# Attention on one core: every key tile weighed in split precision, with part of the rounding moved to transfers

**Profiler page.** The page is one execution under the profiler, slowest core; times in us unless marked ns, Lnnn a source line. Parts: engine busy times, 40 slices in busy tenths (PEclk is TensorE's granted clock), DMA queues, the critical chain, the costliest instruction groups (busy, mean ns, idle before and its releaser), DMA issues. The chain is left out here.

```text
span 2731.4 us, 42753 instructions
## 1 busy us (share of the span) xinstructions
PE 2548.1 (93%) x11776; PEld 1687.2 (62%) x11776; DVE 1678.2 (61%) x2978; ACT 1300.0 (48%) x2688; POOL 357.2 (13%) x305
## 2 busy tenths in 40 slices
PE   7699999999599999999999999999999989998999
PEld 5587777777455555555555554545455547876887
DVE  6722222222278787877788787878787854435544
ACT  2211111111067777777777777767677772102010
POOL 5300000000011111111111111111111113211211
PEclk9899999999789999999999999999999999997999
DMA  5534333333513121313131212213131102112000
GB/s 168 173 103 132 132 132 132 117 123 106 134 37 72 39 70 36 72 36 73 37 73 37 65 45 55 55 38 72 38 72 37 36 23 94 46 38 94 39 31 39
DMA packets 70197, 201.42 MB, mean 74 GB/s; under 512 B 10460, under 2 KB 27868, under 8 KB 63708
## 3 DMA queue, kind: packets, MB, share of 16 engines
q1 hardware_dynamic: 62952, 174.90, 22.8%
q0 software_dynamic: 7040, 24.12, 3.1%
HBM read 122.15 MB, written 76.32 MB: 73 GB/s over the span
## 5 line engine op out<-in xcount | busy, mean ns | idle before, releaser
L916 ACT ACTIVATE pt<-p_t 128x512 f32<-128x512 f32 (+3 forms) x1280 | 671.9, 531 | 374.3 <-PE p_t L1028 203.0
L806 DVE TENSOR_REDUCE top<-p_s 128x1 f32<-128x1024 f32 (+7 forms) x768 | 693.4, 911 | 224.7 <-PE p_s L984 130.6
L1028 PE MATMUL p_t<-qs,ks 100*128 100x512 f32 (+3 forms) x1280 | 513.6, 403 | 19.8 <-issue 17.4
L928 ACT ACTIVATE pt_h<-pt 128x512 fp32r<-128x512 f32 (+1 forms) x896 | 520.9, 581 | 0.1
L866 DVE TENSOR_TENSOR pt_l<-pt,pt_h 128x512 fp32r<-128x512 f32 (+1 forms) x768 | 466.9, 618 | 72.1 <-ACT pt_h L928 69.5
L981 PE MATMUL p_s<-ks,qs 100*128 100x512 f32 (+3 forms) x1280 | 416.2, 395 | 41.3 <-DMA qs<-rows_scratch 24.3
L1028 PEld LDWEIGHTS p_t<-qs,ks 100*128 100x128 f32 x1280 | 242.8, 190 | 338.5 <-ACT pt L916 169.1
L792 POOL TENSOR_TENSOR pt_l<-pt,pt_h 128x512 fp32r<-128x512 f32 x128 | 182.6, 1427 | 1331.8 <-ACT pt_h L928 1079.4
L1048 PE MATMUL p_o<-pt_h,vs 128*65 128x512 f32 (+1 forms) x896 | 354.8, 396 | 0.0
L1050 PE MATMUL p_o<-pt_l,vs 128*65 128x512 f32 (+1 forms) x896 | 333.3, 372 | 0.0
L99 PE MATMUL p_y<-xh,wq_h 128*128 128x512 f32 x768 | 306.5, 399 | 28.2 <-DVE y L511 18.6
(11 more groups left out here) (158 smaller groups left out, 3068.1 us busy)
## 6 DMA issues: line engine op xcount, KB each, us to landing
v_scratch<-v_out SPq DMA_DIRECT2D x32, 784.0 KB, 3.6
vs<-v_scratch SPq DMA_DIRECT2D x32, 784.0 KB
qs<-qh_scratch SPq DMA_DIRECT2D x64, 256.0 KB
ks<-kh_scratch SPq DMA_DIRECT2D x64, 256.0 KB
wq_raw<-in_w_qkv POOLq DMA_DIRECT2D x24, 512.0 KB, 4.2
h_scratch<-w_row SPq DMA_DIRECT2D x16, 512.0 KB, 4.2
qh_scratch<-y_h SPq DMA_DIRECT2D x32, 256.0 KB, 2.8
ql_scratch<-y_l SPq DMA_DIRECT2D x32, 256.0 KB, 3.3
```

The source lines that it names most:

```text
L806: dve.tensor_reduce(top[:, t, c // CHUNK:c // CHUNK + 1], p_s[buf][:, 0:width], AX_X, ALU.max).then_inc(item_used, 1)
L916: act.activation(pt[s % plan.RAW][:, c:], p_t[s % 2][:, c:], ACT.Exp).then_inc(exp_done, 1)
L928: act.activation(pt_h[r][:, c:], pt[s % plan.RAW][:, c:], ACT.Copy).then_inc(high_made, 1)
L1028: last = pe.matmul(p_t[s % 2][:, c:], ks[b][0:KR, k * P:(k + 1) * P], qs[b][0:KR, g * HALF + c:(g + 1) * HALF], start=True, stop=(k < QG * g))
```

**Starting point.**

| | before |
|---|---|
| time, median of 3 runs | 2736.94 us (2711.03 to 2765.02) |
| profiled execution, its own time | 2733.09 us |
| span | 2731.4 us |
| TensorE busy | 2548.1 us (93%) |
| VectorE busy | 1678.2 us (61%) |
| ScalarE busy | 1300.0 us (48%) |
| GpSimd busy | 357.2 us (13%) |
| whole products into `p_o` (L1053) | 768 instructions, 322.1 us |
| split products into `p_o` (L1048, L1050) | 896 each, 354.8 and 333.3 us |
| high halves (L928), low halves (L866, L792) | 896; 768 on VectorE, 128 on GpSimd |

**Computes.**

```python
B, S, _ = hidden_states.shape              # 1, 2048; 32 heads of 32 columns
scores = jnp.einsum('bqhd,bkhd->bhqk', q, k) * SCALE
bias = slopes[:, None, None] * rel[None, :, :]      # rel = key position - query position
scores = jnp.where(causal[None, None], scores + bias[None], -jnp.inf)
attn = jax.nn.softmax(scores, axis=-1)
out = jnp.einsum('bhqk,bkhd->bqhd', attn, v).reshape(B, S, HIDDEN)
return out @ w_proj + b_proj
```

**Modification.** All 40 tiles are split, so the whole product is no longer made. ScalarE no longer copies `pt` for a high half; it takes the exponential a second time, from `p_t`, straight into `pt_h`, for 28 tiles. For the other 12 ("moved") GpSimd issues a transfer from `pt` to `pt_h` whose type change does the rounding. A score buffer is free only when the second exponential has read it. GpSimd subtracts 10 low halves a head (4 before), VectorE 30 (24 before); those of moved tiles are taken six slots after the tile instead of two. The products come 8 slots after the scores (6 before); `pt_h` has 10 buffers and `pt_l` 8 (7 and 7 before).

```diff
-    LAG = 6
+    LAG = 8
+    LATE = 6
+    MOVES = 4
     RAW = 10
-    RING = 7
+    RING = 10
+    LOWS = 8
...
-        whole = [i for i, (u, g, k) in enumerate(self.slots) if QG * g < k < QG * g + QG - 1 or (g, k) in ((3, 4), (3, 9), (2, 5), (1, 2))]
-        self.split = [i not in whole for i in range(n)]
-        self.low = [None if not x else "P" if i in (2, 11, 19, 29) else "D" for i, x in enumerate(self.split)]
+        self.split = [True] * n
+        self.low = [None if not x else "P" if i in (1, 4, 8, 11, 17, 21, 24, 28, 31, 37) else "D" for i, x in enumerate(self.split)]
+        self.moved = [i in (3, 6, 9, 12, 16, 19, 22, 25, 29, 32, 36, 39) for i in range(n)]
+        self.low = ["M" if x else self.low[i] for i, x in enumerate(self.moved)]
...
+        def scores_read(eng, h, s):
+
+            if plan.split[s] and not plan.moved[s]:
+                high_ready(eng, h, s)
+            else:
+                after(eng, exp_done, N * h + s + 1)
...
+            def move_high(h, s):
+
+                _, g, k = plan.slots[s]
+                c = masked_columns(g, k)
+                before = plan.ring_before(h, s)
+                after_plainly(pool, passed, pv_done, N * before[0] + before[1] + 1)
+                after_plainly(pool, passed, exp_done, N * h + s + 1)
+                pool.dma_start(pt_h[plan.ring(s)][:, c:], pt[s % plan.RAW][:, c:]
+                               ).then_inc(high_moved[sum(plan.moved[:s]) % plan.MOVES], 16)
...
-                    low(*back(h, s, 2, N))
+                    for by in (plan.LATE, 2):
+                        at = back(h, s, by, N)
+                        if plan.moved[at[1]] == (by == plan.LATE):
+                            low(*at)
...
                 act.activation(pt[s % plan.RAW][:, c:], p_t[s % 2][:, c:], ACT.Exp).then_inc(exp_done, 1)
-
-            def high(h, s):
...
-                act.activation(pt_h[r][:, c:], pt[s % plan.RAW][:, c:], ACT.Copy).then_inc(high_made, 1)
+                if plan.split[s] and not plan.moved[s]:
+                    r = plan.ring(s)
+                    before = plan.ring_before(h, s)
+                    after(act, pv_done, N * before[0] + before[1] + 1)
+                    act.activation(pt_h[r][:, c:], p_t[s % 2][:, c:], ACT.Exp).then_inc(high_made, 1)
...
-                    after(pe, exp_done, N * before[0] + before[1] + 1)
+                    scores_read(pe, *before)
```

More of the change, by code:

```diff
@@ L580, in __init__ @@
         assert max(t for t, _ in self.items) < n
-        whole = [i for i, (u, g, k) in enumerate(self.slots) if QG * g < k < QG * g + QG - 1 or (g, k) in ((3, 4), (3, 9), (2, 5), (1, 2))]
-        self.split = [i not in whole for i in range(n)]
-        assert sum(self.split) % self.RING == 0
-        self.low = [None if not x else "P" if i in (2, 11, 19, 29) else "D" for i, x in enumerate(self.split)]
+        self.split = [True] * n
+        assert sum(self.split) % self.RING == 0 and sum(self.split) % self.LOWS == 0
+        self.low = [None if not x else "P" if i in (1, 4, 8, 11, 17, 21, 24, 28, 31, 37) else "D" for i, x in enumerate(self.split)]
+        self.moved = [i in (3, 6, 9, 12, 16, 19, 22, 25, 29, 32, 36, 39) for i in range(n)]
+        assert sum(self.moved) % self.MOVES == 0 and all(self.split[i] and self.low[i] == "D" for i, x in enumerate(self.moved) if x)
+        self.low = ["M" if x else self.low[i] for i, x in enumerate(self.moved)]
     def pieces(self, u):
@@ L594, in width, with ring, ring_before @@
         return P * (QG * self.groups[x[1]] + x[2] + 1)
-    def ring(self, s):
-        return sum(self.split[:s]) % self.RING
-    def ring_before(self, h, s):
+    def ring(self, s, size=RING):
+        return sum(self.split[:s]) % size
+    def ring_before(self, h, s, size=RING):
         order = [i for i, x in enumerate(self.split) if x]
-        at = order.index(s) - self.RING
+        at = order.index(s) - size
         return (h, order[at]) if at >= 0 else (h - 1, order[at])
@@ L653, in phase_attention @@
     NI = len(plan.items)
-    NS = sum(plan.split)
+    NA = sum(plan.split) - sum(plan.moved)
+    NM = sum(plan.moved) // plan.MOVES
     assert NI % 2 == 0 and N % plan.RAW == 0 and N % 2 == 0 and NG % 2 == 0 and len(plan.ahead) % 2 == 0
@@ L676, in phase_attention @@
         pt_h = [sb(f"pt_h{k}", [P, HALF], F32R) for k in range(plan.RING)]
-        pt_l = [sb(f"pt_l{k}", [P, HALF], F32R) for k in range(plan.RING)]
+        pt_l = [sb(f"pt_l{k}", [P, HALF], F32R) for k in range(plan.LOWS)]
         ot = [sb(f"ot{k}", [VS, HALF]) for k in range(2)]
@@ L700, in phase_attention @@
         high_made = sem("high_made")
+        high_moved = [sem(f"high_moved{j}") for j in range(plan.MOVES)]
         low_p = sem("low_p")
         low_d = sem("low_d")
+        low_m = sem("low_m")
         pv_done = sem("pv_done")
@@ L719, in high_ready @@
         def high_ready(eng, h, s):
-            after(eng, high_made, NS * h + sum(plan.split[:s + 1]))
+            if plan.moved[s]:
+                m = sum(plan.moved[:s])
+                after(eng, high_moved[m % plan.MOVES], (h * NM + m // plan.MOVES) * 16 + 16)
+            else:
+                after(eng, high_made, NA * h + sum(plan.split[:s + 1]) - sum(plan.moved[:s + 1]))
         def low_ready(eng, h, s):
-            eng_low = {"P": low_p, "D": low_d}[plan.low[s]]
+            eng_low = {"P": low_p, "D": low_d, "M": low_m}[plan.low[s]]
             after(eng, eng_low, plan.low.count(plan.low[s]) * h + plan.low[:s + 1].count(plan.low[s]))
+        def scores_read(eng, h, s):
+            if plan.split[s] and not plan.moved[s]:
+                high_ready(eng, h, s)
+            else:
+                after(eng, exp_done, N * h + s + 1)
         def exists(h):
@@ L780, in _, with low @@
             pool.sem_inc(tables_made, 1)
+            passed = nc.alloc_semaphore("passed_pool")
+            def low(h, s):
+                _, g, k = plan.slots[s]
+                c = masked_columns(g, k)
+                r = plan.ring(s)
+                high_ready(pool, h, s)
+                before = plan.ring_before(h, s, plan.LOWS)
+                after(pool, pv_done, N * before[0] + before[1] + 1)
+                pool.tensor_tensor(pt_l[plan.ring(s, plan.LOWS)][:, c:], pt[s % plan.RAW][:, c:], wide(pt_h[r][:, c:]),
+                                   ALU.subtract).then_inc(low_p, 1)
+            def move_high(h, s):
+                _, g, k = plan.slots[s]
+                c = masked_columns(g, k)
+                before = plan.ring_before(h, s)
[3 more added lines that the diff above has]
+                               ).then_inc(high_moved[sum(plan.moved[:s]) % plan.MOVES], 16)
             def period(h, _):
                 for s in range(N):
[L784 to L792, removed]
+                    if plan.moved[s]:
+                        move_high(h, s)
+                    elif plan.low[s] == "P":
+                        low(h, s)
             heads(pool, period)
@@ L856, in low @@
             def low(h, s):
-                if not exists(h) or plan.low[s] != "D":
+                if not exists(h) or plan.low[s] not in ("D", "M"):
                     return
@@ L862, in low @@
                 r = plan.ring(s)
-                before = plan.ring_before(h, s)
+                before = plan.ring_before(h, s, plan.LOWS)
                 high_ready(dve, h, s)
                 after(dve, pv_done, N * before[0] + before[1] + 1)
-                dve.tensor_tensor(pt_l[r][:, c:], pt[s % plan.RAW][:, c:], wide(pt_h[r][:, c:]), ALU.subtract).then_inc(low_d, 1)
+                dve.tensor_tensor(pt_l[plan.ring(s, plan.LOWS)][:, c:], pt[s % plan.RAW][:, c:], wide(pt_h[r][:, c:]), ALU.subtract).then_inc({"D": low_d, "M": low_m}[plan.low[s]], 1)
             first = plan.period(-1)
@@ L896, in _ @@
             heads(dve, period)
-            for s in range(N - 2, N):
-                low(H - 1, s)
+            for s in range(N, N + plan.LATE):
+                for by in (plan.LATE, 2):
+                    if s - by < N and plan.moved[s - by] == (by == plan.LATE):
+                        low(H - 1, s - by)
             for i, (x, n, d) in enumerate(tail(plan)):
@@ L953, in period @@
                     exponentials(h, b, s)
-                    high(*back(h, s, 1, N))
                     for i, (t, x, n, _) in enumerate(items):
@@ L962, in _ @@
             heads(act, period)
-            high(H - 1, N - 1)
             for u in range(NG):
@@ L1049, in weigh @@
                     low_ready(pe, h, s)
-                    last = pe.matmul(p_o[u % 2][0:VS, c:], vs[b][:, k, 0:VS], pt_l[r][:, c:], start=False, stop=final)
+                    last = pe.matmul(p_o[u % 2][0:VS, c:], vs[b][:, k, 0:VS], pt_l[plan.ring(s, plan.LOWS)][:, c:], start=False, stop=final)
                 else:
```

**Forecast.** TensorE (about 41.7 us) and VectorE (40 us), waiting for each other, were to bound a head at 43.5 us, 3.0 less; over 32 heads 96 us, so 2,737 - 96 = 2,641, say 2,640 us, range 2,585 to 2,725.

**After the run.** Slower: a run takes 1.8% more time than it did.

| | before | after |
|---|---|---|
| time, median | 2749.69 us (4 runs, the three of above and one more) | 2773.44 us (4 runs, 2769.85 to 2775.7) |
| ratio | | 1.018, 95% interval 1.0095 to 1.0266 |
| span of the profiled execution | 2731.4 us | 2768.2 us |
| one head, 1000 to 2000 us of the span | 46.7 us | 47.9 us |

The change made the kernel slower; the forecast was 2,640 us. The ratio compares the fast runs: before, 2711.03 and 2736.94 us, while the two others lie over 1.5% above the fastest and count as slow. Whether the loss is over 2% stays open. Against two later sets of 13 runs of the kernel before, medians 2739.3 and 2736.74 us, it is 1.2 and 1.3%.

The account below looks back on a forecast made before the run.

Parts of the forecast that it names:

- TensorE's relief: TensorE in the attention: splitting the twelve whole tiles saves 4.8 us a head, leaving about 41.7 if nothing else bound.
- an allowance of 1.8 us: Each attention head: time above TensorE's 41.7 us, for two engines waiting for each other in order, making 43.5 us.
- VectorE term: VectorE in the attention: 37.1 us a head plus some 3 for six more low halves, 40 us.
- The step that failed: Rounding transfers of moved tiles: each has six slots, about 6 us, to complete.
- The way to the slower side: GpSimd's rounding transfers or issues much slower, VectorE stalled: 1.5 us more a head, 2,785 us; slower by over 2%: 0.09.
- 28 second exponentials for 28 copies: ScalarE, each head: second exponentials replace as many copies, no more work, but each holds a score buffer longer.

**Why the prediction was wrong.**

**The main cause is one late transfer a head.** All seven large loads of the head after next, 2.3 MB, are issued at one point of each head, within 3.7 us, and keep the DMA engines full for about 12 us. The change puts a rounding transfer on the path inside that stretch. Most transfers land in 2.3 us; this one took 9.5 in the median, up to 10.9, and VectorE wants it six slots after its tile, which was 6.5 us in the head looked at. TensorE and VectorE, which walk the tiles in order, then stood about 3 us in every head: 57 and 67 us of waiting in 1,000. With the same loads, all bytes kept, but issued one at a time over the head, the changed kernel took 2650.67 us instead of 2773.44, 0.9715 of the kernel before (0.9634 to 0.9795). With the loads cut to 16 columns it took 2652.86 us, and the same cut changed nothing in the kernel before (ratio 1.0011, 0.996 to 1.0063).

**TensorE's relief was read in the right direction and a little too small.** The prediction took 4.8 us of TensorE's work a head away, from the distance between starts (0.98 us for a whole tile, 0.48 for a split one). TensorE was busy 44.7 us a head before. With the loads and GpSimd's subtractions both cut to 16 columns, and TensorE 97% busy, it was 39.4, and a head took 40.7 us, below the 41.7 that the prediction gave TensorE alone.

**That the spread-out kernel met the forecast is in part luck.** With the burst spread out a head took 43.9 us, where 43.5 was forecast, and the kernel was within 11 us of 2,640. But the forecast got there with 41.7 us of TensorE and an allowance of 1.8 us, given without any working, for two engines that don't both stay full. The first was too high and the second stood in for a VectorE term that was too small. In the run VectorE set the pace, busy 96% of the time with 42.3 us of work a head, and with both cuts the two were 97% and 94% busy.

**The step that failed** is "a moved tile has six slots, about 6 us, for its transfer". It put the wait for the transfer at nothing; it was 3.2 us a head. No landing time stood beside those 6 us, only the time of the issue (0.53 us, read from transfers elsewhere in the program), and the step never asked what else is in the queues at that point of the head. The trace of before shows it: in the attention the DMA share is 0.23 on average, but 0.97 from 1511 to 1521 us and 0.01 shortly before and after. The average hid the only stretch that mattered. These rows are of the kernel before (us, PE, PEld, DVE, ACT, POOL, granted clock, DMA share, GB/s):

```profile
1500.00:1510.00 10.00, 9.91 (x47) 5.06 (x47) 6.90 (x12) 7.68 (x18) 1.36 (x1) 1.00 0.01 3
1511.00:1521.00 10.00, 10.00 (x47) 5.46 (x46) 9.43 (x15) 7.61 (x16) 1.30 (x1) 1.00 0.97 231
1522.00:1532.00 10.00, 9.88 (x52) 5.80 (x50) 9.19 (x16) 9.65 (x19) 1.47 (x1) 1.00 0.01 2
```

**The way to the slower side had the right effect and the wrong source.** It named rounding transfers, or their issue, that take much longer than plain ones, with GpSimd behind and VectorE stalled in order, and put that at 2,785 us. VectorE did stall in order. But the rounding transfers were not slow by themselves, 0.57 us to issue and 2.3 us to land, and GpSimd was not behind: it issued the late one in its slot.

**VectorE's term was too small.** The prediction had 40 us a head, from 0.68 us for a low half. It was 42.5, since the mean of a 512-column low half rose to 817 ns. Its cause is GpSimd's ten subtractions a head, four before: cut to 16 columns each, they left the low half at 684 ns and VectorE at 38.9 us a head, and the changed kernel at 2715.82 us, 58 us less. With the loads cut as well it took 2562.21 us, 91 us less than with the loads cut alone. In the traces of these kernels, of a subtraction of GpSimd's and one of VectorE's that overlap, the second to start waits until the first is nearly done. Before, 66 of GpSimd's 85 in 1,000 us began behind one of VectorE's, and GpSimd paid (1.43 us in the mean of all, against 1.27 when it starts first); with ten a head, 159 of VectorE's 398 of 512 columns began behind one of GpSimd's, and VectorE pays. The Trainium skill, SBUF — State Buffer, in the section on the two separate sides of SBUF, says that VectorE, in an instruction with two SBUF inputs, and GpSimd, in one that reads SBUF, share a port pair under an exclusive lock, which goes for the whole instruction to the one that starts first. By that rule, the traces agree but for the end: VectorE took 0.68 us alone and 1.16 us when GpSimd was 0.67 us into its 1.27, and in the 121 clear overlaps it went on some 0.13 us before GpSimd's recorded end.

**The clock fell too, and what it cost is not separated.** TensorE's granted clock was 0.99 of full speed over the stretch before and 0.95 after: 24 times in 1,000 us it went to the lower of its two levels, 109 us in all, against 5 times and 27 us before. Eighteen of the 24 came in or right behind one of the 21 stalls, the other six elsewhere. These three stretches of the changed kernel show one behind a stall (us, PE, PEld, DVE, ACT, POOL, granted clock, DMA share, GB/s):

```profile
1114.00:1120.00 6.00, 2.97 (x16) 1.80 (x14) 2.56 (x4) 2.59 (x7) 0.62 (x2) 1.00 1.14 274
1120.00:1126.00 6.00, 5.18 (x16) 3.36 (x17) 5.24 (x9) 2.42 (x5) 1.54 (x2) 0.72 0.13 38
1126.00:1132.00 6.00, 5.46 (x32) 3.44 (x31) 5.99 (x10) 5.07 (x12) 3.56 (x5) 1.00 0.28 87
```

TensorE is busy for half of the stall's stretch, and 16 instructions then fill 5.2 us at 0.72, where 32 take 5.5 us at 1.00 (their shapes differ); 0.72 is a mean of the two levels, 1.2 and 2.4 GHz. With the burst spread out the clock was at 0.98. A head took 4.0 us less there than in the changed kernel; 3.2 of them are VectorE's waits for the transfer, so by estimate the clock and all else have 0.8 us.

**The second exponential probably costs something too.** With no transfers at all, all 40 high halves by ScalarE, the kernel took 2703.79 us, 0.9898 of before: faster than with the late transfer, slower than with transfers that land in time. TensorE waited 113.9 us in 1,000 for the second exponential to free a score buffer, against 29.2 in the changed kernel. No run separates this from the rest of that edit. The prediction counted 28 second exponentials for 28 copies as no more work, which holds for the change as made (ScalarE busy 34.5 us a head before, 33.7 after), and gave the longer hold no price of its own.

**What to carry to other kernels.**

Before a transfer is put in front of an engine that works in order, look for the DMA share in the slices around the moment of its issue, not at the mean, and set the worst landing there against the slack. Where bulk loads have a whole period to arrive, issue them one at a time: here it cost nothing and turned a kernel 1.8% slower than before into one 2.8% faster. And when GpSimd takes such subtractions from VectorE, look at which of the two starts first where they overlap, for here the second paid the rest of the first.

**What was not expected of the hardware.**

- A 256 KB transfer issued from GpSimd took 9.5 us (median of its slot) amid a 2.3 MB burst of loads issued from SyncE, and 2.3 us in the median of all. The Trainium skill, DMA: Bandwidth & Descriptors, in the section on queues, rings and completion order, says that a DMA engine takes turns between its queues by packets; by that rule a transfer shares the burst's time and neither waits for its end nor is untouched. The trace agrees only in part: once begun, the transfer's packets ran among those of the loads, but the first of them came 4.9 us after the issue began (median of 28 heads, 4.6 at least), behind some 190 packets of the loads, against 1.1 us with the loads cut. What held it that long is open.
- GpSimd's subtraction of 512 columns stretched a VectorE low half that starts 0.67 us behind it from 0.68 to 1.16 us; in the kernel before, with four such subtractions a head, VectorE's 512-column mean stayed at 684 ns.
- Two engines bound to each other by 40 tiles a head ran 97% and 94% busy in the run with both cuts.
